# Turning, splitting and multiplying the first two pairs in other pieces and another order

### Which function is being tuned?

```
x:        (128, 64, 1024) float32
cond:     (128,) int32, each 0 to 15
weights:  (16, 64, 64) float32
w_q:      (1024, 1024) int8; scale, bias: (1024,) float16

W   = weights[cond]                          # (128, 64, 64)
y   = einsum('bct,bcd->bdt', x, W)
w   = w_q.astype(float16) * scale[None, :]   # (1024, 1024)
out = x + (einsum('bsi,io->bso', y, w) + bias)
```

### Which lines change?

Pairs 0 and 1 are turned, split and multiplied in pieces of 2, 2 and 4 blocks, the two pairs in turn (before: pair 0 in two halves, pair 1 turned at once, low parts in pieces of 2, 2 and 4). Block 1 of the weight is scaled and widened in two halves of 512 columns. Pair 2 gets an `xt_hi` and an `xt_lo` of its own (index 2), so that their filling no longer waits for pair 0's products; pairs 3 and later use buffers 1 and 0 as before. The products of pairs 0 and 1 come in another order, with the same number of them, and 13 idle products stand ahead of them where 16 stood. ScalarE takes the table's second copy between the two halves of pair 0's g, and VectorE moves its work on the table's low part and on pair 3 accordingly.

```diff
--- before.py
+++ after.py
@@ -55,7 +55,12 @@
     TWO = 2
     GP = HALVES * BP
     DMA = 16
-    WARM = (5, 16)
+    WARM = (5, 13)
+    PIECES = [slice(0, 2), slice(2, KT // 2), slice(KT // 2, KT)]
+    W_HALVED = 1
+    THIRD = 2
     S3_LATE = 4
     WQ_BLOCKS = [(0, 2), (2, 4), (4, KT)]
     WQ_BLOCK_OF = [n for n, (lo, hi) in enumerate(WQ_BLOCKS) for _ in range(lo, hi)]
@@ -64,7 +69,11 @@
     LAST = PAIRS - 1
     END_PIECES = [slice(0, NH), slice(NH, NH + NH // 2), slice(NH + NH // 2, O)]
     EARLY = 5
-    KH = KT // 2
+    W_PARTS = [(k, c) for k in range(KT)
+               for c in ([slice(h * NH, (h + 1) * NH) for h in range(HALVES)] if k == W_HALVED else [slice(0, O)])]
+    W_COUNT = [max(n for n, (j, _) in enumerate(W_PARTS) if j == k) + 1 for k in range(KT)]
     x_pairs = x.rearrange("(n b) c t -> n (b c) t", b=BP)
     out_pairs = out.rearrange("(n b) d o -> n (b d) o", b=BP)
@@ -111,8 +120,9 @@
         idle = sb("idle", [P, NH], fp16)
         xq = [sb(f"xq{s}", [P, NQ, TQ], fp32) for s in range(SLOTS)]
         xt = [sb(f"xt{s}", [P, KT, P], fp32) for s in range(TWO)]
-        xt_hi = [sb(f"xt_hi{s}", [P, KT, P], fp32r) for s in range(TWO)]
-        xt_lo = [sb(f"xt_lo{s}", [P, KT, P], fp32r) for s in range(TWO)]
+        xt_hi = [sb(f"xt_hi{s}", [P, KT, P], fp32r) for s in range(TWO + 1)]
+        xt_lo = [sb(f"xt_lo{s}", [P, KT, P], fp32r) for s in range(TWO + 1)]
         gg = [[sb(f"gg{s}_{b}", [P, O], fp32r) for b in range(BP)] for s in range(TWO)]
         cw = [[sb(f"cw{s}_{b}", [P, 2 * D], fp32r) for b in range(BP)] for s in range(TWO)]
...
@@ -266,28 +276,20 @@
                 pool.wait_ge(s_x[s], DMA * (r + 1))
                 nc.gpsimd.tensor_tensor(res[s][:, :], res[s][:, :], bias_bc[:, :], ALU.add).then_inc(s_xb, 1)
...
+            def first_low(pair, n):
+                last = n == len(PIECES) - 1
+                pool.wait_ge(s_xt if last else s_first[pair]["xt"], pair + 1 if last else n + 1)
+                pool.wait_ge(s_xthi if last else s_first[pair]["xt_hi"], pair + 1 if last else n + 1)
+                nc.gpsimd.tensor_tensor(xt_lo[pair][:, PIECES[n], :], xt[pair][:, PIECES[n], :],
+                                        xt_hi[pair][:, PIECES[n], :].bitcast(fp32), ALU.subtract
+                                        ).then_inc(s_xtlo if last else s_first[pair]["xt_lo"], 1)
             for n in range(2):
                 nc.gpsimd.memset(end_w[n][:, :].bitcast(fp32), 0.0).then_inc(s_end_zero, 1)
-            first_low(0, slice(0, 2))
-            first_low(0, slice(2, KH))
-            first_low(0, slice(KH, KT))
-            first_low(1, slice(0, 2))
-            first_low(1, slice(2, KH))
-            first_low(1, slice(KH, KT))
-            pool.wait_ge(s_g, HALVES)
-            take_low(2, 0)
+            for n in range(len(PIECES)):
+                first_low(0, n)
+                first_low(1, n)
+            take_low(2, THIRD)
             pool.wait_ge(s_bias, DMA)
             add_bias(0, 0)
             add_bias(1, 0)
...
@@ -342,18 +344,16 @@
                     nc.scalar.activation(gg[two][b][rows(b), cols(h)], g_ps[two][h][rows(b), :], ACT.Copy
                                          ).then_inc(s_ghi, 1)
...
+            def widen(n):
+                k, c = W_PARTS[n]
+                act.wait_ge(s_w16, n + 1)
+                nc.scalar.activation(w[:, k, c], w16[:, k, c], ACT.Copy).then_inc(s_w, 1)
+            def first_high(pair, n):
+                last = n == len(PIECES) - 1
+                act.wait_ge(s_xt if last else s_first[pair]["xt"], pair + 1 if last else n + 1)
+                nc.scalar.activation(xt_hi[pair][:, PIECES[n], :], xt[pair][:, PIECES[n], :], ACT.Copy
+                                     ).then_inc(s_xthi if last else s_first[pair]["xt_hi"], 1)
             def table_high(at):
                 nc.scalar.activation(parts[:, :, at:at + D], table[:, :, :], ACT.Copy).then_inc(s_thi, 1)
@@ -379,22 +379,25 @@
             widen(0)
             widen(1)
             first_high(0, 0)
-            first_high(0, 1)
             widen(2)
             first_high(1, 0)
             widen(3)
+            first_high(0, 1)
             first_high(1, 1)
-            for k in range(KH, KT):
-                widen(k)
+            widen(4)
+            first_high(0, 2)
+            first_high(1, 2)
+            for n in range(5, len(W_PARTS)):
+                widen(n)
+            take_high(2, THIRD)
             act.wait_ge(s_table, BP * DMA)
             table_high(0)
+            act.wait_ge(s_g, HALVES)
+            g_high(0, 0, 0)
             table_high(2 * D)
-
-
-            act.wait_ge(s_g, HALVES)
-            take_high(2, 0)
-            for h in range(HALVES):
-                g_high(0, 0, h)
+            g_high(0, 0, 1)
             act.wait_ge(s_thi, 2)
             act.wait_ge(s_tlo, 1)
             act.wait_ge(s_cond, DMA)
@@ -478,18 +481,20 @@
                                             gg[two][b][rows(b), cols(h)].bitcast(fp32), ALU.subtract
                                             ).then_inc(s_glo, 1)
-            def first_turn(h):
-                dve.wait_ge(s_xq[0], DMA * NQ)
+            def first_turn(pair, n):
+                ks = PIECES[n]
+                dve.wait_ge(s_xq[pair], DMA * NQ)
                 nc.vector.transpose(
-                    xt[0][:, h * KH:(h + 1) * KH, :].rearrange("p j (q c) -> p q j c", c=Q),
-                    xq[0][:, :, h * KH * Q:(h + 1) * KH * Q].rearrange("p q (j t) -> p q j t", t=Q)
-                ).then_inc(s_xt if h else s_first[0]["xt"], 1)
-
-            def scale_w(k):
-                if k == 0:
+                    xt[pair][:, ks, :].rearrange("p j (q c) -> p q j c", c=Q),
+                    xq[pair][:, :, ks.start * Q:ks.stop * Q].rearrange("p q (j t) -> p q j t", t=Q)
+                ).then_inc(s_xt if n == len(PIECES) - 1 else s_first[pair]["xt"], 1)
+            def scale_w(n):
+                k, c = W_PARTS[n]
+                if n == 0:
                     dve.wait_ge(s_scale_ps, HALVES)
                 dve.wait_ge(s_wq[WQ_BLOCK_OF[k]], DMA * NQ)
-                nc.vector.tensor_tensor(w16[:, k, :], wq_sb[:, k, :], o_ps[1][:, :], ALU.mult).then_inc(s_w16, 1)
+                nc.vector.tensor_tensor(w16[:, k, c], wq_sb[:, k, c], o_ps[1][:, c], ALU.mult).then_inc(s_w16, 1)
             def add_up(pair, two):
                 at_least(dve, s_res, pair - 1)
@@ -501,25 +506,30 @@
             scale_w(0)
             scale_w(1)
-            first_turn(0)
-            first_turn(1)
             scale_w(2)
-            transpose(1, 1, 0, 1)
-            for k in range(3, KT):
-                scale_w(k)
+            first_turn(0, 0)
+            scale_w(3)
+            first_turn(1, 0)
+            first_turn(0, 1)
+            first_turn(1, 1)
+            scale_w(4)
+            first_turn(0, 2)
+            first_turn(1, 2)
+            for n in range(5, len(W_PARTS)):
+                scale_w(n)
             dve.wait_ge(s_xtlo, 1)
             transpose(2, 2, 0, 0)
+            dve.wait_ge(s_xtlo, 2)
+            transpose(3, 3, 0, 1)
+            g_low(0, 0, 0)
             dve.wait_ge(s_table, BP * DMA)
             dve.wait_ge(s_thi, 1)
             nc.vector.tensor_tensor(parts[:, :, D:2 * D], table[:, :, :], parts[:, :, 0:D].bitcast(fp32),
                                     ALU.subtract).then_inc(s_tlo, 1)
-            dve.wait_ge(s_xtlo, 2)
-            transpose(3, 3, 0, 1)
-
-
-            for pair in range(TWO):
-                for h in range(HALVES):
-                    g_low(pair, pair, h)
+            g_low(0, 0, 1)
+            for h in range(HALVES):
+                g_low(1, 1, h)
             add_up(0, 0)
             dve.wait_ge(s_xtlo, 3)
             transpose(4, 0, 1, 0)
...
@@ -594,11 +605,13 @@
             def first_part(pair, part, k):
                 for h in range(HALVES):
+                    if part is xt_hi:
+                        pe.wait_ge(s_w, W_COUNT[k] - (1 - h if k == W_HALVED else 0))
                     nc.tensor.matmul(g_ps[pair][h][:, :], part[pair][:, k, :], w[:, k, cols(h)],
                                      start=(k == 0 and part is xt_hi), stop=False)
             def first_blocks(pair, k):
-                pe.wait_ge(s_w, k + 1)
+                pe.wait_ge(s_w, W_COUNT[k])
                 for h in range(HALVES):
                     product(pair, h, k)
@@ -616,30 +629,35 @@
                 keep_warm(WARM[1])
-                pe.wait_ge(s_first[0]["xt_hi"], 1)
-                for k in range(2):
-                    pe.wait_ge(s_w, k + 1)
-                    first_part(0, xt_hi, k)
-                pe.wait_ge(s_first[0]["xt_lo"], 1)
-                for k in range(2):
-                    first_part(0, xt_lo, k)
-                pe.wait_ge(s_first[0]["xt_lo"], 2)
-                first_blocks(0, 2)
-                pe.wait_ge(s_first[1]["xt_hi"], 1)
-                for k in range(2):
```

(57 more changed lines are left out.)

### Where does the old version spend its time?

How to read it: one execution, slowest core, us unless ns; L and a number is a source line. 1 busy time by engine, 2 the same in 40 slices (tenths; PEclk the granted TensorE clock), 3 DMA queues, 4 the chain that set the end, 5 groups by cost and what they waited for, 6 DMA issues and landing times.

```text
span 551.4 us, 9465 instructions
## 1 busy us (share of the span) xinstructions
PE 546.7 (99%) x2331; PEld 436.0 (79%) x2331; DVE 422.0 (77%) x464; ACT 391.8 (71%) x591; POOL 439.5 (80%) x202
## 2 busy tenths in 40 slices
PE   9999999999999999999999999999999999999997
PEld 4788888888888888888888888888888888888885
DVE  7888778778777787777787787777777877877865
ACT  5986776767777777767667767777776676676773
POOL 3589787887887887877977878878778779778785
PEclk9999999999999999999999999999999999999999
DMA  8947655655656656557556556566565575575323
GB/s 237 277 136 252 217 175 179 222 165 184 195 181 195 193 181 197 175 167 224 180 167 210 176 185 202 176 193 189 168 214 184 175 203 176 175 215 166 115 114 114
DMA packets 57306, 102.68 MB, mean 186 GB/s; under 512 B 6449, under 2 KB 40498, under 8 KB 57298
## 3 DMA queue, kind: packets, MB, share of 16 engines
q1 hardware_dynamic: 56402, 101.80, 59.7%
q10 hardware_dynamic: 896, 0.79, 0.5%
HBM read 69.01 MB, written 33.55 MB: 186 GB/s over the span
## 4 chain that ended last, share of the span: by engine, by line
PE 99%; DVEq 0%; issue 0%; DVE 0%
PE g_ps L581 86%; PE o_ps L645 11%; PE o_ps L593 1%; PE g_ps L597 1%; PE g_ps L672 0%; PE o_ps L610 0%; DVEq L89 0%; DVE idle L462 0%; DVE res L539 0%; DVEq L538 0%
## 5 line engine op out<-in xcount | busy, mean ns | idle before, releaser
L581 PE MATMUL g_ps<-w,xt_lo 128*128 128x512 f32 x1016 | 402.3, 396 | 0.0
L581 PE MATMUL g_ps<-w,xt_hi 128*128 128x512 f32 x1016 | 401.5, 395 | 0.0
L342 ACT ACTIVATE gg<-g_ps 64x512 fp32r<-64x512 f32 x252 | 149.5, 593 | 122.4 <-PE g_ps L581 119.1
L581 PEld LDWEIGHTS g_ps<-w,xt_lo 128*128 128x128 f32 x1016 | 191.3, 188 | 46.2
L581 PEld LDWEIGHTS g_ps<-w,xt_hi 128*128 128x128 f32 x1016 | 190.5, 188 | 46.0 <-issue 0.6
L263 POOL TENSOR_TENSOR res<-res,both 128x1024 f32<-128x1024 f32 x62 | 149.7, 2415 | 87.2 <-DVE both L499 87.2
L477 DVE TENSOR_TENSOR gg<-g_ps,gg 64x512 fp32r<-64x512 f32 x252 | 173.6, 689 | 48.3 <-ACT gg L342 42.3
L499 DVE TENSOR_TENSOR both<-o_ps,low 64x1024 f32<-64x1024 f32 x124 | 151.6, 1222 | 68.3 <-ACT low L365 66.4
L257 POOL TENSOR_TENSOR xt_lo<-xt,xt_hi 128x1024 fp32r<-128x1024 f32 x62 | 149.3, 2409 | 9.4 <-ACT xt_hi L329 9.4
L267 POOL TENSOR_TENSOR res<-res,bias_bc 128x1024 f32<-128x1024 f32 x64 | 137.8, 2154 | 0.0
L365 ACT ACTIVATE low<-o_ps 64x1024 f32<-64x1024 f32 x124 | 125.7, 1014 | 3.1 <-PE o_ps L645 1.6
(11 more groups left out here) (39 smaller groups left out, 35.7 us busy)
## 6 DMA issues: line engine op xcount, KB each, us to landing
res<-in_x_dram SPq DMA_DIRECT2D x64, 512.0 KB, 4.3
xq<-in_x_dram SPq DMA_DIRECT2D x252, 128.0 KB, 3.2
out_dram<-res SPq DMA_DIRECT2D x62, 512.0 KB, 3.0
out_dram<-res SPq DMA_DIRECT2D x3, 256.0 KB, 2.0
xq<-in_x_dram ACTq DMA_DIRECT2D x4, 128.0 KB, 3.7
wq_words<-in_L_ffn_w_q_dram SPq DMA_DIRECT2D x4, 128.0 KB, 4.4
table<-in_L_cond_weights_dram SPq DMA_DIRECT2D x2, 256.0 KB, 5.4
wq_words<-in_L_ffn_w_q_dram ACTq DMA_DIRECT2D x4, 64.0 KB, 3.0
```

The lines of the kernel that those rows point to most:

```text
L342: nc.scalar.activation(gg[two][b][rows(b), cols(h)], g_ps[two][h][rows(b), :], ACT.Copy).then_inc(s_ghi, 1)
L581: last = nc.tensor.matmul(g_ps[two][h][:, :], part[two][:, k, :], w[:, k, cols(h)], start=(k == 0 and part is xt_hi), stop=(k == KT - 1 an ...
```

### How long did it take before?

| | |
|---|---|
| median of three runs | 554.07 us (553.48 to 554.91) |
| the profiled execution, its own time | 553.26 us |
| its span | 551.4 us |
| TensorE matmul busy | 546.7 us, 99% of the span |
| VectorE / ScalarE / GpSimd busy | 422.0 / 391.8 / 439.5 us |
| chain that ended last | PE 99% |
| granted TensorE clock, mean | 1.0 |

### What was predicted before the run?

TensorE was taken to bound the kernel from its first product at 8.97 us to the end. Gains of 0.65 and 0.2 us less 0.1 us gave 0.75 us, so 553.3 us, within 552.3 to 554.3 us.

### Did it help?

Slower: a run takes 0.59% more time than it did.

The changed kernel takes 557.41 us (median of six runs, 557.08 to 557.80) against 553.98 us (553.33 to 555.14), a ratio of 1.0059 with a 95% interval of 1.0046 to 1.0073. It is slower by 3.4 us. The profiled execution took 557.08 us with a span of 555.3 us, 3.9 us more than the span before.

What follows compares the result with a forecast made beforehand.

Steps and rivals of the forecast that it cites:

- only holes and the time before the first product can matter: TensorE, whole kernel: number of products of pairs unchanged, so only the stretch before 8.97 us and later holes can give time.
- the old hole of 0.2 us at pair 2: TensorE's step from 23.78 to 24.21 us, waiting for pair 2's low part; own buffers were to gain 0.2 us.
- The gain at the first product: Opening: smaller ScalarE pieces and fewer idle products let TensorE start near 8.3 instead of 8.97 us, 0.65 us gained.
- every piece of pairs 0 and 1 come in time: Opening: all pieces of pairs 0 and 1 ready when TensorE needs them, though some by only a few tenths.
- the two gains: 0.65 us from the earlier first product and 0.2 us from closing the hole at pair 2.
- the term for the table's work: Table work between the halves of pair 0's g: the first stage 3 may wait about 0.1 us.
- The forecast's own way to a slower kernel: Opening: pair 1's first piece or the weight's third block late, stalling 2.5 us in all, 555.8 us; slower given 0.04.

### Why was the prediction wrong?

**The main cause.** The change moves the work on the conditional table to where it delays TensorE twice. With nothing but that order put into the kernel before, the time went from 553.93 to 556.22 us, with holes of 1.09 and 1.07 us in TensorE's products. With that work alone put ahead of pair 0's g in the changed kernel, the time fell from 557.41 to 554.25 us. TensorE is busy at one product each 0.233 us for the whole loop, so what is lost in the first 36 us is never given back: the lag behind the kernel before is 2.29 us at pair 2 and still 2.28 us 490 us later.

**What was right.** The prediction said that only holes and the time before the first product can matter, that the first product would come earlier, and that the old hole of 0.2 us at pair 2 would close. These three hold. The gain at the first product was put at 0.65 us and measured 1.08 us in the traced execution, and 0.4 to 1.0 us in six other kernels with the same opening, each traced once: here ScalarE's first piece was ready at 7.83 us, and the idle products ended at about the same time. The prediction also had every piece of pairs 0 and 1 come in time, and that failed: about 0.35 us was lost again where pair 1's x landed late for VectorE (0.34 us of waiting for the load); alternating between pairs asks for pair 1 sooner. Together the two gains were forecast at 0.85 us. Without its wait before pair 0's stage 3 the changed kernel would have started that stage 0.90 us earlier than the kernel before (1.98 less 1.08 us), and the three versions in which this wait was removed did start it 0.33, 0.62 and 0.72 us earlier. So these two terms were about right, if anything a little high.

**The step that failed** was the term for the table's work, priced at 0.1 us of waiting before pair 0's stage 3. It measured 1.98 us there, and brought a second wait, 1.05 us before pair 3, that the sum did not have. The prediction does not say how it came to 0.1 us. Three things that it does not mention make up the difference.

First, the table's low part on VectorE took 1.23 us in the kernel before. In its new place it met GpSimd's addition of the bias and took 2.32 us: it ended 1.13 us behind the GpSimd addition that was running when it began. With GpSimd's additions held back, and nothing else changed, it took 1.23 us again and the wait fell from 1.98 to 0.87 us. Placed where it met GpSimd's subtraction instead it took 2.59 us and again ended 1.1 us behind it; placed where GpSimd had nothing to do it took 1.18 us. The Trainium skill, "SBUF — State Buffer", section "Who interferes with whom", says that a VectorE instruction with two SBUF inputs contends with a GpSimd instruction that reads SBUF, that the pair of ports the two engines share is an exclusive lock, and that the order of issue decides which of them blocks; the traces agree in each of these placements. It also says that a VectorE instruction with at most one SBUF input, outside the two-port modes, does not contend: the remainders of g, one operand in PSUM, took 1.41 us for two beside the same additions, 0.69 us each as in the whole kernel. A look at which GpSimd operation would run at 22.8 us, and at where both inputs lie, would have priced this term at over a microsecond.

Second, ScalarE's copies of pair 0's matrices took 0.51 us for two in the kernel before, where the table had long been ready. When ScalarE has to wait for the table first, its register loads come behind the wait and stand in the open: from the end of the table's low part at 25.16 us to the end of the second copy at 27.07 us are 1.9 us. With the loads taken ahead of the wait the copies ended at 25.92 us, and the kernel took 555.43 us.

Third, the prediction named one wait and stopped at the first stage 3. ScalarE's work from pair 0's g to pair 3's high part is one chain without a pause, and GpSimd's low part of pair 3 follows it by 3.6 us. In the kernel before, that low part ended at 33.04 us and TensorE wanted it at 33.59 us: 0.55 us to spare. The chain came 2.65 us later in the changed kernel (high part of pair 3 at 32.05 instead of 29.40 us) and TensorE's need only 1.2 us later, so TensorE waited 1.05 us. Part of this is not the late copies. With the first wait entirely removed, the second still measured 0.93 us, because a 1.0 us table copy now stood inside the chain and the new product order completes pair 0's g four products, 0.93 us, later in TensorE's sequence. Taking the copy off ScalarE brought the wait to nothing and the kernel to 553.29 us; putting pair 0's products first brought it to 0.29 us.

**The forecast's own way to a slower kernel** was that the alternating opening would stall for 2.5 us. It was the wrong place: that stall was about 0.35 us, and at most 0.58 us in the other traces. The real one lay behind the opening.

**Why the gain was small at best.** Even the version without any of these waits was only slightly faster (553.29 us against 554.19 us of the kernel before beside it; a ratio of 0.9987, interval 0.9975 to 0.9999), since all that the opening can give is the microsecond before its first product. In its trace the products led by 0.34 us up to pair 61, and VectorE's last result by 0.05 us, so the trace does not show the whole 0.9 us between the medians.

**What is left.** The products explain 2.6 us of the 3.4: 2.28 us arise in the first 36 us, and 0.3 us at stage 3 of pair 62, which waited longer for VectorE's remainder of that pair's g. That wait is not tied to the new opening: with only the table order moved in the kernel before it is there as well (0.32 us, against 0.10 us in the kernel before). Its cause is open. In the profiled execution the last store also landed later behind VectorE's last result, 3.8 instead of 2.5 us. In the changed kernel's trace a 16 KB transfer of instructions begins at about 552.4 us, 0.9 us behind VectorE's last result, while the last store is under way, and the last 16 packets of that store land one after another until 554.3 us. The trace of the kernel before has the same transfer, but at about 552.6 us, behind its landed store and outside its span. The changed kernel from 551.5 us to its end, and the kernel before from 552 to 553 us:

```profile
q8 instruction: 1, 0.02, 1.5%
...
q8 instruction: 1, 0.02, 5.8%
```

Of the other seven traces, the two with the transfer 0.9 us behind the last result also end 3.8 us behind it; four have the transfer 3.7 us behind and one shows none, and these five end 2.5 to 2.6 us behind. The times of a kernel lie in two groups to match: with GpSimd's additions held back, five executions took 554.66 to 555.25 us and five 555.85 to 556.46 us, and the kernel before took 553.05 to 554.06 us in 17 of 27 executions and 554.50 us or more in ten. So medians that differ by less than a microsecond can differ by the share of such executions alone. Nothing was run to move that transfer, so that it causes the longer end, and that it did so in the runs behind the medians, is only argued.

### What carries over to other kernels?

When one engine is busy from the first product to the last, price a reordering of side work by the engine that will run beside it in its new place, and by what waits behind it, not by its duration in the old place. Follow an unbroken chain on a helper engine to the next thing that the busy engine needs from it, and note how much is to spare: here 0.55 us, so that starting the busy engine a microsecond earlier could bring only about that much until something left that chain. Load registers ahead of a wait if the load itself does not need what is waited for.

### What did the runs show of the hardware that was not expected?

- The subtraction of two SBUF tiles on VectorE (128x1024, float32) took 1.18 to 1.23 us when no GpSimd operation was running as it began, 1.71 us when it began 0.6 us before the end of one, and 2.32 and 2.59 us when it began 1.2 and 1.5 us before the end of one. Each time it ended about 1.1 us behind that GpSimd operation. GpSimd's next addition waited in its turn: two took 5.22 instead of 4.24 us.
- Two ScalarE copies through a register index took 0.51 us in a row, and 0.67 us from the start of one to the start of the next when their register loads came behind a wait.
- All these runs kept the granted clock at 0.998 or more in their profiles, and the loop's period at 8.39 us.
